# Layer-norm rows of the next pair read once in the Strassen phase, and the first tile's q and k transposed by TensorE

**Profile.** How to read it: one execution, slowest core, us unless ns; L and a number is a source line. 1 busy time by engine, 2 the same in 40 slices (tenths; PEclk the granted TensorE clock), 3 DMA queues, 4 the chain that set the end, 5 groups by cost and what they waited for, 6 DMA issues and landing times.

```text
span 3181.1 us, 54557 instructions; the slowest of 8 cores (3153.1 to 3181.1 us)
## 1 busy us (share of the span) xinstructions
PE 2991.2 (94%) x17632; PEld 1405.8 (44%) x17632; DVE 1711.7 (54%) x2422; ACT 1435.2 (45%) x2112; POOL 560.1 (18%) x688
## 2 busy tenths in 40 slices
PE   7598899999999999999999999999999999999997
PEld 3243444444444444444444444444444444444443
DVE  6255544377554664546735566355664566444751
ACT  3233544446443553445534465444644455544430
POOL 1010003210033002130022300322003210033006
PEclk9799999999999999999999999999999999999999
DMA  9967598565675646765557656565566655565535
GB/s 207 207 162 176 158 239 223 164 231 190 178 224 177 209 160 180 226 206 185 162 173 217 206 188 171 177 196 206 189 184 185 189 200 182 157 199 196 174 123 173
DMA packets 255838, 600.27 MB, mean 189 GB/s; under 512 B 150608, under 2 KB 150608, under 8 KB 238416
## 3 DMA queue, kind: packets, MB, share of 16 engines
q1 hardware_dynamic: 210320, 447.86, 45.3%
q0 software_dynamic: 45248, 148.93, 17.8%
HBM read 520.16 MB, written 70.25 MB: 186 GB/s over the span
## 4 chain that ended last, share of the span: by engine, by line
PE 75%; DMA 9%; issue 5%; DVE 4%; ACT 3%; SPq 2%; POOL 1%; DVEq 0%; ACTq 0%; POOLq 0%
PE psB L416 17%; PE psA L377 16%; PE psB L429 13%; PE psA L429 13%; PE psA L543 7%; PE psB L396 3%; DMA WD<-wdT_s 2%; PE psA L494 2%; SPq L1164 2%; DMA WS<-guT_s 2%; DMA XS<-x 2%; PE psA L513 2%; ACT PT L756 1%; PE psA L524 1%; DVE PT L1010 1%
## 5 line engine op out<-in xcount | busy, mean ns | idle before, releaser
L416 PE MATMUL psB<-WD,HID 128*128 128x512 f16 x2704 | 638.5, 382 | 24.9 <-DMA WD<-wdT_s 23.6
L1010 DVE TENSOR_TENSOR PT<-PT,EB 128x1024 bf16<-128x1024 bf16 x248 | 200.6, 823 | 509.0 <-ACT PT L725 508.3
L377 PE MATMUL psA<-WA,XN 128*128 128x512 f16 x1984 | 437.6, 381 | 8.9 <-DMA WA<-wkT_s 3.9
L416 PEld LDWEIGHTS psB<-WD,HID 128*128 128x128 f16 x2704 | 249.7, 98 | 312.1 <-issue 38.5
L725 ACT ACTIVATE PT<-psA 128x1024 bf16<-128x1024 f32 x248 | 240.3, 1021 | 183.3 <-PE psA L494 183.3
L1394 POOL TENSOR_TENSOR GB<-GB,SBS 128x512 f32<-128x512 f32 x128 | 149.1, 1164 | 987.9 <-DVE GB L977 986.2
L377 PEld LDWEIGHTS psA<-WA,XN 128*128 128x128 f16 x1984 | 192.8, 98 | 248.3 <-issue 20.9
L668 ACT ACTIVATE SQ<-psA 128x512 f32<-128x512 f32 x256 | 152.9, 597 | 244.3 <-PE psA L377 218.2
L898 DVE TENSOR_REDUCE STAT<-SQ 128x8 f32<-128x512 f32 x256 | 174.9, 683 | 109.1 <-ACT SQ L668 101.4
L543 PE MATMUL psA<-WA,AOF 128*128 128x512 bf16 x1024 | 231.7, 380 | 0.0
L377 PE MATMUL psA<-XS,XN 128*128 128x512 f16 x896 | 198.0, 379 | 0.0
(11 more groups left out here) (175 smaller groups left out, 4751.1 us busy)
## 6 DMA issues: line engine op xcount, KB each, us to landing
WD<-wdT_s SPq DMA_DIRECT2D x164, 512.0 KB, 4.3
WS<-guT_s SPq DMA_DIRECT2D x56, 896.0 KB, 5.9
QF<-guT_s SPq DMA_DIRECT2D x56, 896.0 KB, 5.7
KV<-guT_s SPq DMA_DIRECT2D x56, 896.0 KB, 5.4
XE<-x POOLq DMA_DIRECT2D x128, 256.0 KB, 5.9
out<-XE POOLq DMA_DIRECT2D x128, 256.0 KB, 4.0
WA<-woT_s SPq DMA_DIRECT2D x30, 1024.0 KB, 6.8
XE<-x POOLq DMA_DIRECT2D x60, 512.0 KB, 5.3
```

The lines of the kernel that those rows point to most:

```text
L377: i = t.matmul(bank(tc), XN[u][:, 512 * dc + 128 * tc:512 * dc + 128 * tc + 128], w[:, 512 * dc:512 * dc + 512], start=(dc == 0), stop=(dc ...
L416: i = t.matmul(bank(4 + tc), hid_at(hc, u, tc), w[:, 512 * k:512 * k + 512], start=(hc == 0), stop=(hc == HCN - 1))
L1010: v.tensor_tensor(PT[:, o:o + 1024], PT[:, o:o + 1024], EB[:, o:o + 1024], ALU.mult).then_inc(em_done, 1)
```

**Timings so far.**

| | before |
|---|---|
| time, 2 runs | 3184.99 and 3318.47 us, median 3251.73 |
| profiled execution | 3182.66 us, its span 3181.1 us |
| spans of the 8 cores | 3153.1 to 3181.1 us |
| TensorE matmul busy | 2991.2 us (94%) |
| VectorE busy | 1711.7 us (54%) |
| ScalarE busy | 1435.2 us (45%) |
| GpSimd busy | 560.1 us (18%) |
| DMA | 600.27 MB, mean 189 GB/s |
| HBM read | 520.16 MB |

**Task.**

```python
xn = layernorm(x)
q, k, v = l2norm(heads(xn @ Wq.T)), l2norm(heads(xn @ Wk.T)), heads(xn @ Wv.T)
s = (softmax(q @ k.T + alibi, window of 128) @ v) @ Wo.T      # 16 heads of 64
h = silu(xn @ w_gate.T) * (xn @ w_up.T)                        # 3072 hidden
x = x + s * silu(h @ w_down.T)
```

**Modification.** The first tile's q and k are transposed by TensorE into PSUM banks 4 to 7 and copied out by ScalarE (q) and VectorE (k). The rows of the next pair are loaded once, into two buffers; in the stages 5, 9, 13 and 17 of the Strassen phase of pairs 1 to 6, VectorE takes the statistics of two chunks, and one stage later the root, the scale and the normalisation of the same two chunks follow. The loads ahead into other buffers (`load_xp`) are gone, with the waits that guarded those buffers. In pair 0, the first two chunks of pair 1 are loaded earlier.

```diff
-RAW_STAT, RAW_ROOT, RAW_AP = (62, 78), (68, 84), (69, 88)
+RAW_STAT, RAW_ROOT, RAW_AP = (65, 80), (70, 86), (71, 88)
 FIRST_ORDER = (4, 5, 6, 7, 0, 1, 2, 3)
 STAT_STAGE = 5
-ROOT_STAGE, AP_STAGE = (14, 8), (16, 10)
...
-        X4 = (XL[0], XL[1], DB, HID[:, 22528:24576].bitcast(F32))
-
-
-        XP = (WS0[:, 0:2048].bitcast(F32), XS[:, 4096:6144].bitcast(F32))
-
-        def xl_n(sp, c):
-
-            return (4 if sp == 2 else 8 + 4 * (sp - 3)) + c // 2 + 1
+        X4 = (XL[0], XL[1], HID[:, 22528:24576].bitcast(F32), DB)
...
+            def first_transpose(kind):
+                rows = PT if kind == "q" else TM
+                for tc in range(TCN):
+                    t.wait_ge(nrm_done, nu_n(kind, 0, 1, tc))
+                    take(4 + tc)
+                    bc = bank(4 + tc).bitcast(BF16)
+                    for ec in range(DCN):
+                        i = t.transpose(bc[:, 128 * ec:128 * ec + 128],
+                                        rows[:, 1024 * tc + 128 * ec:1024 * tc + 128 * ec + 128],
+                                        IDT[:, :])
+                    i.then_inc(tr_done, 1)
+                    holder[4 + tc] = (tq_ev if kind == "q" else tk_ev, tc + 1)
...
+                    if ci == 0 and qb == 0 and g == 0:
+                        t.wait_ge(tq_ev, 4)
+                        t.wait_ge(tk_ev, 4)
+                    elif ci == 0 and qb == 0:
                         for tc in range(TCN):
-                            t.wait_ge(qt_ld[tc], 16 * (g + 1))
-                            t.wait_ge(kt_ld[tc], 16 * (g + 1))
+                            t.wait_ge(qt_ld[tc], 16 * g)
+                            t.wait_ge(kt_ld[tc], 16 * g)
...
+                            if g == 0 and eh == 0 and kind != "q":
+                                first_transpose("q" if kind == "k" else "k")
...
-            def ln_root(sp):
-                a.wait_ge(mv_done, 8 * sp + 8)
-                a.activation(st(RSTD0, 8), STAT[:, MV0:MV0 + 16].rearrange("p (t u) -> p t u", u=2)
-                             [:, :, 1], AF.Sqrt, bias=CST[:, 0:1]).then_inc(ln_rt, 1)
+            def ln_root(sp, two):
+                c = 2 * two
+                a.wait_ge(mv_done, 8 * sp + c + 2)
+                a.activation(st(RSTD0 + c, 2), STAT[:, MV0 + 2 * c:MV0 + 2 * c + 4].rearrange(
+                                 "p (t u) -> p t u", u=2)[:, :, 1], AF.Sqrt, bias=CST[:, 0:1]
+                             ).then_inc(ln_rt, 1)
 
             def ln_apply(sp, c):
-                a.wait_ge(ln_nm, sp + 1)
-                a.wait_ge(xl_ld[c % 2], 16 * xl_n(sp, c))
+                a.wait_ge(ln_nm, 4 * sp - 6 + c // 2 + 1)
                 if c < 4:
...
+                    if g == 0 and kind == "k" and at == 4:
+                        for tc in range(TCN):
+                            a.wait_ge(tr_done, tc + 1)
+                            a.copy(QF[:, :].rearrange("p (ec t) -> p ec t", ec=DCN)
+                                   [:, :, 128 * tc:128 * tc + 128],
+                                   bank(4 + tc).bitcast(BF16).rearrange("p (ec t) -> p ec t", ec=DCN)
+                                   ).then_inc(tq_ev, 1)
...
+                two = (i - STAT_STAGE) // 4
+                rows = sp < LAST and i in range(STAT_STAGE + 1, STAT_STAGE + 17, 4)
+                if rows:
+                    ln_root(sp + 1, two)
...
-                if sp < LAST:
-                    late = sp > 1
-                    if i == ROOT_STAGE[late]:
-                        ln_root(sp + 1)
-                    if i in range(AP_STAGE[late], AP_STAGE[late] + 8, 2):
-                        ln_apply(sp + 1, i - AP_STAGE[late])
-                        ln_apply(sp + 1, i - AP_STAGE[late] + 1)
+                if rows:
+                    ln_apply(sp + 1, 2 * two)
+                    ln_apply(sp + 1, 2 * two + 1)
...
-                if sp == 2:
-                    rows = XL[c % 2]
-                    v.wait_ge(xl_ld[c % 2], 16 * (c // 2 + 1))
-                else:
-                    rows = XP[c % 2]
-                    v.wait_ge(xp_ld[c % 2], 16 * (4 * (sp - 3) + c // 2 + 1))
+                v.wait_ge(xl_ld[c % 2], 16 * (4 * (sp - 2) + c // 2 + 1))
                 if c == 0:
                     v.wait_ge(ln_ap, 8 * sp)
                 for hf in range(2):
                     v.bn_stats(st(BN0 + 12 * c + 6 * hf, 6),
-                               rows[:, 512 * hf:512 * hf + 512]).then_inc(bn_done, 1)
+                               XL[c % 2][:, 512 * hf:512 * hf + 512]).then_inc(bn_done, 1)
                 v.wait_ge(bn_done, 16 * sp + 2 * c + 2)
                 v.bn_aggr(st(MV0 + 2 * c, 2), st(BN0 + 12 * c, 12)).then_inc(mv_done, 1)
 
-            def ln_scale(sp):
-                v.wait_ge(ln_rt, 9 + sp)
-                v.reciprocal(st(RSTD0, 8), st(RSTD0, 8)).then_inc(ln_rc, 1)
-                v.wait_ge(ln_rc, 9 + sp)
-                v.scalar_tensor_tensor(st(NMR0, 8), STAT[:, MV0:MV0 + 16].rearrange(
-                                           "p (t u) -> p t u", u=2)[:, :, 0], -1.0, st(RSTD0, 8),
-                                       ALU.mult, ALU.mult).then_inc(ln_nm, 1)
+            def ln_scale(sp, two):
+                c = 2 * two
+                n = 10 + 4 * (sp - 2) + two + 1
+                v.wait_ge(ln_rt, n)
+                v.reciprocal(st(RSTD0 + c, 2), st(RSTD0 + c, 2)).then_inc(ln_rc, 1)
+                v.wait_ge(ln_rc, n)
+                v.scalar_tensor_tensor(st(NMR0 + c, 2), STAT[:, MV0 + 2 * c:MV0 + 2 * c + 4].rearrange(
+                                           "p (t u) -> p t u", u=2)[:, :, 0], -1.0,
+                                       st(RSTD0 + c, 2), ALU.mult, ALU.mult).then_inc(ln_nm, 1)
...
-                    elif sp < LAST:
-                        v.wait_ge(bn_done, 16 * (sp + 1) + 16)
...
+                if sp < LAST and i in range(STAT_STAGE + 1, STAT_STAGE + 17, 4):
+                    ln_scale(sp + 1, (i - STAT_STAGE) // 4)
...
-                    if sp == 1 and i in range(STAT_STAGE, STAT_STAGE + 8):
-                        ln_stat(sp + 1, i - STAT_STAGE)
-                    if i == ROOT_STAGE[sp > 1]:
-                        ln_scale(sp + 1)
+                    if i in range(STAT_STAGE, STAT_STAGE + 16, 4):
+                        ln_stat(sp + 1, (i - STAT_STAGE) // 2)
+                        ln_stat(sp + 1, (i - STAT_STAGE) // 2 + 1)
...
-                    if 1 < sp < LAST:
-                        for c in range(4 * u, 4 * u + 4):
-                            ln_stat(sp + 1, c)
...
+                        for tc in range(TCN):
+                            v.wait_ge(tr_done, 4 + tc + 1)
+                            v.tensor_copy(k_at(0, tc), bank(4 + tc).bitcast(BF16).rearrange(
+                                "p (ec t) -> p ec t", ec=DCN)).then_inc(tk_ev, 1)
...
-            for tc in range(TCN):
-                transpose_q(0, tc)
             store_gu(2)
             store_gu(3)
-            for tc in range(TCN):
-                transpose_k(0, tc)
...
-                    if sp < LAST:
-                        s.wait_ge(bn_done, 16 * (sp + 1) + 14)
...
-            def load_xp(sp, c):
-                u, tc = divmod(c, 4)
-                if c < 2:
-                    gp.wait_ge(m6_done, NGRP * (sp - 2) - 2 + 2 * c)
-                else:
-                    gp.wait_ge(bn_done, 16 * sp + 2 * (c - 2) + 2)
-                gp.dma_start(XP[c % 2], x_rows(2 * sp + u, tc)).then_inc(xp_ld[c % 2], 16)
-
             def load_xl(sp):
-                for k in range(0 if sp == 2 else 8, 16):
-                    c = k % 8
+                for c in range(8):
                     u, tc = divmod(c, 4)
-                    if k >= 10:
+                    if c >= 2:
                         gp.wait_ge(ln_ap, 8 * sp + c - 1)
-                    elif k >= 2 and sp == 2:
-                        gp.wait_ge(bn_done, 16 * sp + 2 * (k - 2) + 2)
                     gp.dma_start(XL[c % 2], x_rows(2 * sp + u, tc)).then_inc(xl_ld[c % 2], 16)
...
-                if i == 17:
+                if i == 13:
                     gp.wait_ge(ln_ap, 8)
+                    load_x1(range(2))
+                elif i == 15:
+                    gp.wait_ge(pj_done, pj_n("k", 1, 1, 3))
                     gp.wait_ge(red_done, nu_n("k", 1, 1, 3))
-                    load_x1(range(4))
+                    load_x1(range(2, 4))
...
-                ahead = sp + 2 if 0 < sp < LAST - 1 else 0
-                if ahead:
-                    load_xp(ahead, 0)
-                    load_xp(ahead, 1)
                 for n in range(4):
                     load_xe(sp, n)
-                if ahead:
-                    load_xp(ahead, 2)
-                    load_xp(ahead, 3)
```

More of the change, by code:

```diff
@@ L225, in build_nc, with k_at @@
         VM = KV[:, 3072:6192]
+        def k_at(g, tc):
+            if tc == 0:
+                return KH[g % 2][:, :].rearrange("p (ec t) -> p ec t", ec=DCN)
```

(30 more changed lines are left out.)

**After the run.** The edit cost 1.1% of the run time.

The kernel after the change took 3220.5 us (median of 11 runs), the kernel before 3187.92 us (median of 10). The ratio is 1.0107 with a 95% interval of 1.0075 to 1.0139: slower by about 1%, which is outside the forecast range, with an interval that lies wholly on the slower side. The ratio leaves out executions in which a die ran long at a lower clock (in one of the kernel before, of 3654.44 us, all four cores of a die averaged 0.81 of full speed); the medians hold such executions.

The account below looks back on a forecast made before the run. TensorE was taken to bound the kernel, its matmuls busy 94% of the span. Gains of 28 + 10 + 8 = 46 us against 50 lost, on 3185 us, gave 3187 us, between 3155 and 3212; within 2% had chance 0.93.

Parts of the forecast that it names:

- the losing side: Strassen phases: VectorE's new statistics stall TensorE about 2.1 us in each of four places in six pairs, 50 us lost.
- The statistics of two chunks on VectorE: Strassen phase, behind odd stages: 3.1 us against 0.9 us slack, 50 us lost, about 4 of it already there in pair 1.
- The start: Start of the kernel: the 30.4 us wait for k's DMA transposes goes, 64 TensorE transposes cost about 5; 28 us gained.
- a better clock: Start, clock granted at 0.7: with the pause gone, some 3 us of slow matmuls should go too.
- Pair 1's rows loaded earlier: Pair 0: TensorE's 13.0 us wait for VectorE's attention scaling, put down to statistics awaiting pair 1's rows; about 10 us gained.
- The attention phases: Attention phases, relieved of the statistics, give back about 4 us.
- the winning side: Gains summed as 28 + 10 + 8 = 46 us, for the start, pair 0, and the remaining two terms of about 4 each.

**Why the prediction was wrong.**

Forecast was no change within 2%, at 3187 us between 3155 and 3212 us: 46 us gained against 50 us lost (added to its base of 3185 us these give 3189 us, not 3187). Measured were 3220.5 us, 1.07% slower. The main cause of the outcome is what the change puts into the Strassen phases of pairs 1 to 6: they take 975.5 us instead of 907.4 us, 68.1 us more; with the first tile transposed by DMA again, so that only the rows change is left, it is 68.5 us more. There TensorE waits 41.7 us for VectorE, which takes the statistics, and 29.1 us for ScalarE, which reloads its tables for the square roots. What the change won elsewhere, 36 us, does not cover that. The step that failed on the losing side is the second of these waits, for which the forecast had no term.

**The statistics of two chunks on VectorE: the mechanism was right, and the size near.** The prediction said that 3.1 us of statistics, placed behind an odd stage with 0.9 us of slack, stall TensorE 2.1 us in 24 places, 50 us. The wait for VectorE's sum is 41.7 us in 24 places, 1.74 us on average and 2.1 us at most. Both figures of the difference were a little off. In the place that was read, the sum ended at 1063.15 us and the product started at 1064.29 us, a slack of 1.14 us; and the statistics put 2.96 us between VectorE's last instruction and the sum (1072.14 to 1075.10 us) where there had been 0.10 us, so they push it back by 2.86 us. 2.86 less 1.14 is 1.72 us, and the wait there is 1.71 us. With the statistics cut to 16 of 512 columns this wait vanished and the phases were 46.1 us shorter; placed behind even stages, where VectorE has an idle gap, it fell to 1.0 us.

**The root on ScalarE: a term that was missing, about 29 us.** The prediction listed no cost for ScalarE. But a root for every two chunks brings a table load of 1.28 us, and the next tanh brings another one; that is two loads in each of 24 places, 48 in all, where the kernel before had one root per pair and 12 loads. TensorE waits 29.1 us for ScalarE's copy, against 5.5 us before. With a copy in place of the square root the wait went and the phases were 31.5 us shorter. The short statistics left this wait untouched (29.5 us), so it doesn't come from a late VectorE. The two cuts together are worth 77.6 us, more than the 68.1 us; most of the difference is that they also take away the 7.7 us of the same two waits that the kernel before had.

The Trainium skill says on the page "ScalarE: Activation LUTs", in the section "What ACT_TABLE_LOAD costs", that a switch of the table set takes about 1283 ns for the load and about 1380 ns of drain, 2.66 us in all. The trace agrees with the first number, 1.28 us. It differs on the second: the square root starts 0.01 us after the load's end (1075.22 plus 1.28, then 1076.51), and no drain shows in ScalarE's timeline on either side. The same page has sqrt and tanh in different sets (section "Table sets: the hidden batching unit"); the trace agrees, as here each root did take a load on its way in and one on its way out.

**The start: the wait was read rightly, what stood behind it was not.** The prediction gave 28 us for the end of a 30.4 us wait for the transposes of k, less 5 us for 64 transposes on TensorE and with 3 us for a better clock. The transposes cost about 4 us (32 of them take 1.95 us). With the transposes on TensorE alone the first scores start 27.5 us earlier (107.4 instead of 134.9 us), but the whole kernel gains 0.2%, with an interval that touches none. The products that fill the attention need weights that GpSimd's queue casts, and the cast of the fifth block did not move, first before (core 4), then after (core 3):

```profile
80.69 0.53 POOL L1339 DMA_DIRECT2D WS<-gu  x1 [20.25 <-DMA guT_s<-WS]
```

```profile
80.53 0.53 POOL L1350 DMA_DIRECT2D WS<-gu  x1 [21.78 <-DMA guT_s<-WS]
```

Its two transfers land 26.9 us after their issue before and 32.5 us after the change (mean of the two), with the DMA engines busy for most of that time. Before, it was there when the first scores started at 136.64 us; now TensorE reaches it early and stands for 10.0 to 15.2 us on the eight cores. This is the timeline of core 3 after the change:

```profile
105.89 0.62 PE L507 MATMUL psA<-QF,KH 64*128 64x128 bf16 x16 [0.82 <-ACT KV L709]
116.53 6.23 PE L406 MATMUL psB<-XN,WS 128*128 128x512 f16 x16 [10.01 <-DMA WS<-gu]
122.69 0.62 PE L507 MATMUL psA<-QF,KV 64*128 64x128 bf16 x16
126.11 6.56 PE L406 MATMUL psB<-XN,XS 128*128 128x512 f16 x16 [2.79 <-DMA XS<-gu]
```

The 3 us for a better clock did not come either. The 16 matmuls behind each pause take 6.23 and 6.56 us. Before (core 4) the same two groups took 5.57 and 3.63 us:

```profile
137.61 5.57 PE L396 MATMUL psB<-XN,WS 128*128 128x512 f16 x16
...
143.67 3.63 PE L396 MATMUL psB<-XN,XS 128*128 128x512 f16 x16
```

The clock granted to core 3 is 0.5 (1.2 GHz) from 108 to 122 us, over the new pause of 10 us, and again from 125 to 132 us. In the medians, tile 0's attention takes 95.6 us from its first scores to its last output product instead of 76.2 us, which is 19.4 of the 27.4 us given back. What takes back the rest up to the first Strassen phase no run isolates.

**Pair 1's rows loaded earlier: the wait went, and the gain did not last.** The prediction gave 10 us for a 13.0 us wait of TensorE for VectorE's attention scaling in pair 0, which it put down to statistics waiting for pair 1's rows. The longest such wait is 3.2 us after the change. With the rows change alone, tile 1's attention, from the end of its projections to its last output product, takes 89.6 instead of 97.5 us, 8 us less; but tile 1's projections end 3.8 us later and the products behind it take 3 us more, so the last of them starts only 1 us earlier (394.3 instead of 395.4 us). No run isolates what took it back.

**The attention phases: the sign was right, the cause and the size were not.** The prediction gave 4 us, from VectorE's relief; measured are 30.8 us in six phases. In the kernel before, moving two of the four statistics from ahead of the first tile's attention to behind it bought nothing (1380.7 us against 1375.1 us), though VectorE had stood there 11.8 us for a load. Cutting the loads ahead to 64 of their 1024 columns bought 26.4 us (1348.7 us). The change reads the rows once, 25 MB less from HBM. The loads ahead had shared the DMA engines with weights and transposed keys that TensorE was waiting for: without them the wait for the down weights falls from 21.7 to 10.2 us (medians of the cores), and the waits for transposed keys behind the first one, about 11 us, are gone. The prediction had no term for the loads.

Set side by side, the forecast and the medians are: start and pair 1's rows -38 and -5.0, attention -4 and -30.8, Strassen +46 and +68.1. The forecast had 42 us on the winning side and 36 us came, but that is luck: 33 of the 38 us at the start were not there, and the attention phases gave 27 us more than forecast, from loads that it had not priced. What is left of the miss is in the Strassen phases, 8 us too much for the statistics and 29 us too little for ScalarE.

**What to carry to other kernels.**

Before a small job goes into a tight phase, write down for each engine that it touches when its next result is due, and count what the job brings with it: a square root between two tanh is 0.3 us of work and 2.6 us of table loads, and four roots of two chunks bring eight loads where one root of eight brings two. With one root per phase, as in the kernel before, TensorE waited 5.5 us in all for ScalarE's copy; taking the root where its table is already loaded is another way, which no run here tried. A wait that goes only pays as far as the next resource is early, so look up when the thing behind it is ready; and a load is not free just because the engine that waits for it has time: ask what stands behind it in the DMA engines.

**What was not expected of the hardware.**

**A granted clock of 0.81 on two cores.** In the profiled execution of the changed kernel, cores 0 and 1 were granted 0.81 for most of the time from 95 to 254 us, the other six cores 1.00 in their longer stretches. The windows of the same 117 us, core 3 and then core 0 (matmul busy and number, then weight loads, VectorE, ScalarE, GpSimd, granted clock, DMA share, GB/s):

```profile
137.00:254.00 117.00, 113.22 (x674) 53.17 (x673) 69.66 (x120) 47.37 (x72) 10.57 (x20) 1.00 0.65 161
```

```profile
137.00:254.00 117.00, 115.20 (x594) 50.47 (x597) 57.57 (x97) 37.37 (x52) 9.51 (x18) 0.81 0.62 150
```

Both are busy, but core 0 gets 594 matmuls done instead of 674. It reaches the first Strassen product at 644.4 us, where the median is 624.0 us, and is the slowest core of that execution. It is no property of the change: with the short statistics cores 2 and 3 had it, from 430 to 589 us, and the other kernels' profiled executions didn't show it. That is why the accounts above are medians over the cores.

The Trainium skill, on the page "TensorE: Matmul & The Clock Gate", in "Part 1: The HAM clock gate", tells of a peak-current limiter that takes a whole die to 13/16 of the clock, 81.2%, once three of its cores run dense matmuls, and holds it while the load lasts. The level agrees with the 0.81 here. In this execution the extent does not: two cores of a die had it and the other two did not, it ended after about 160 us, and all eight cores ran dense matmuls at mean granted clocks of 0.981 to 0.992.

**A longer pause costs more than itself.** With the statistics behind even stages, TensorE's waits for ScalarE's copy grew to 110.3 us, but the Strassen phases were 142 us longer than before. After the 4.62 us pause four matmuls took 1.87 us instead of 1.03 us. The granted clock had fallen from 1.00 to 0.5 (from 2.4 to 1.2 GHz) and stayed there from 1080 to 1086 us. What part of the 142 us this makes was not separated. The pauses of 1.5 to 1.7 us in the changed kernel, in the places shown above, did not do this: the four matmuls behind them took 1.02 us.
